# Mamba stage: GpSimd adds the squares of the four channel blocks before TensorE sums them over the channels

## The chip, the cores and the metric

The kernel runs on one core of a Trainium2 chip. Its five engines (TensorE, VectorE, ScalarE, GpSimd and SyncE, in the profile PE, DVE, ACT, POOL and SP) each work through an instruction stream of their own and wait for each other by semaphores. The metric is the device time of one execution in microseconds.

## The reference, cut to what matters

Two layers run one after the other: a Mamba block with a gated feed-forward part, a feed-forward part with looked-up weights, an attention part and a mixture of experts. The change touches the end of the Mamba block alone, the gated normalisation in front of the output projection. For 2 x 1024 tokens:

```python
def rmsnorm(x, w, eps=EPS):
    return x * jax.lax.rsqrt(jnp.mean(x * x, axis=-1, keepdims=True) + eps) * w
...
y = ssd_chunked(x_h * dt[..., None], dt * A, B_h, C_h)
y = y + Dp[None, None, :, None] * x_h
y = y.reshape(b, l, D_INNER)          # D_INNER = 512
y = rmsnorm(y * jax.nn.silu(z), norm_w)
return y @ out_proj_w                 # 512 x 256
```

The mean of the squares runs over 512 channels for each token.

## The kernel before

The 2048 tokens are 16 tiles of 128 tokens (`TILES`), in four groups of four (`TG`). In the Mamba stage a tile holds channels on the 128 partitions and tokens along the free dimension; the 512 channels are four blocks (`Z_BLOCKS`) of 128. So `gated`, `gated_hi`, `gated_lo` and `squares` are tiles of 128 x 4 x 128.

Each engine has a function of its own in `mamba_stage` with a loop `for n in range(TILES + 1)`, written out by hand (lines 1030, 1116, 1227 and 1337). In iteration n the engines make the state-space part of tile n and finish tile n - 1; they also project and convolve the blocks of the next group of tiles, one to three blocks for each n, while there is a next group (up to n = 12).

The end of tile n - 1 goes so. VectorE writes `gated` = y times the gate (line 1216, at the end of iteration n - 1). ScalarE copies it to `gated_hi` (1097, rounded for the fast matmul type) and squares it into `squares` (1098). GpSimd makes `gated_lo` = `gated` - `gated_hi` (1330). TensorE sums `squares` over the channels with a column of ones (1014), four matmuls for the four blocks into one column of PSUM bank 5; in full fp32 each has two passes in the trace, so 8 records for each tile. VectorE turns that column into `out_var` (1189), GpSimd raises it to the power -1/2, `out_root` (1326). TensorE multiplies `gated` with the output weights in three passes for each block (lines 54 to 56, 12 matmuls of 256 columns); VectorE scales the result by `out_root` and adds it to the stream `u_tok` (1195).

What sets the order around it:

- TensorE in iteration n: transposes (947) and scores (953) of tile n, decay rows (963), early projections (54 to 56 with `in`), the sum of squares (1014), the output matmuls, the mask (972), the skip term (985, into bank 5, after `out_var` has been read), values and state (993, 999, 1006), late projections.
- Output matmuls wait for their PSUM bank, and where the block that had it is a gate block, for VectorE's `zs` (1175), which stands behind `out_var` in VectorE's order in the iterations where that is so.
- VectorE: convolution taps (1156, three for each block) with the copy or clearing of three carried columns (1161 or 1159), `mixed` (1183), `out_var`, gates (1175), further taps, `u_tok` (1195), state (1206, 1210) and `gated`. In iterations with n % 4 = 3 the taps of the late block come after `mixed` and before `out_var`; otherwise before `mixed`.
- GpSimd: `gated_lo` (1330), `xdt_decayed` (1319, read by 1006), `steps` (1305, in every fourth iteration), `c_scaled` for the next tile (1312, read by 999), `out_root` (1326), and in the last iterations pieces of the feed-forward weights (1289, 1291, 1298).

The step that is changed is `output` in TensorE's function:

```python
pe.wait_ge(done["squares"], n + 1)
for m in range(Z_BLOCKS):
    last = pe.matmul(s.psum[:, 5, 0:1], squares[:, m, :], s.ones[:, 0:1], start=m == 0,
                     stop=m == Z_BLOCKS - 1)
last.then_inc(done["out_sums"], 1)
```

Of the kernel before, what the change touches and what calls it, by code (L numbers as in the profile page):

```python
# [10 lines left out]
ALU = mybir.AluOpType  # L11
# [15 lines left out]
Z_BLOCKS = INNER // P  # L27
# [673 lines left out]
def mamba_stage(nc, sems, mem, s, w, dma, u, ff, norm_next):  # L701
# [8 lines left out]
    def sem(what):  # L710
        return sems.enter_context(nc.semaphore(f"mamba_{what}"))

    def sb(what, shape, dt=F32):
        return mem.enter_context(nc.sbuf_tensor(f"mamba_{what}", shape, dt))
# [1 line left out]
    names = ("prep dt_rows dt_copied dt_product dt_biased dt_exp dt_log dt_log_in dt_done sums_ready sums_copied decay_rate "  # L716
             "projected evacuated conv_sum conv_tanh conv_done gate_tanh gate_done "
             "cum_ready cum_hi cum_done steps rows_ready masks masked row_exp leaves turned xb_copied mixed scores_ready c_scaled "
             "xdt_decayed skip_ready y_ready y_taken state_ready state_done gated_hi squares gated_lo out_sums out_var "
             "out_root out_done")  # L720

    done = {n: sem(n) for n in names.split()}
# [14 lines left out]
    xdt_decayed = sb("xdt_decayed", [P, HEADS, HEAD])  # L737
# [5 lines left out]
    gated_hi = sb("gated_hi", [P, Z_BLOCKS, P], F32R)  # L743
    gated_lo = sb("gated_lo", [P, Z_BLOCKS, P], F32R)
    squares = sb("squares", [P, Z_BLOCKS, P])
    out_var = sb("out_var", [P, 1])
# [33 lines left out]
    def bank_of(user):  # L780
        return s.psum[:, 6 + ring.index(user) % 2, :]
# [138 lines left out]
    def tensor(pe):  # L920
# [88 lines left out]
            last.then_inc(done["state_ready"], 1)  # L1009

        def output(n):
            pe.wait_ge(done["squares"], n + 1)
            for m in range(Z_BLOCKS):
                last = pe.matmul(s.psum[:, 5, 0:1], squares[:, m, :], s.ones[:, 0:1], start=m == 0,
                                 stop=m == Z_BLOCKS - 1)
            last.then_inc(done["out_sums"], 1)

            bank_free(pe, ("out", n))
            pe.wait_ge(done["gated_lo"], n + 1)
            for m in range(Z_BLOCKS):  # L1020
                last = three_passes(pe, bank_of(("out", n))[:, 0:D], pair_at((gated_hi, gated_lo), slice(None), m),
                                    pair_at(w["out"], slice(None), m), m == 0, m == Z_BLOCKS - 1)
            last.then_inc(done["out_sums"], 1)
# [120 lines left out]
    def vector(dve):  # L1144
# [53 lines left out]
        def take_values(n):  # L1198
            par, q = chunk_at(n)
            dve.wait_ge(done["y_ready"], n + 1)  # L1200
            if n % CHUNKS == CHUNKS - 1:
                dve.memset(state[:, :, :], 0.0)
                dve.wait_ge(done["state_ready"], 1 + n + 1)
                dve.drain().then_inc(done["state_done"], 1)
            else:
                dve.tensor_tensor(state[:, :, :], state[:, :, :],
                                  row_exp[:, n % 2, :, P - 1:P].to_broadcast([P, REP, HEAD]), ALU.mult)
                dve.drain()
                dve.wait_ge(done["state_ready"], 1 + n + 1)
                dve.tensor_tensor(state[:, :, :], state[:, :, :],  # L1210
                                  s.psum[:, 4, 256:512].rearrange("p (r d) -> p r d", r=REP),
                                  ALU.add).then_inc(done["state_done"], 1)

            dve.wait_ge(done["gated_lo"], n)
            dve.wait_ge(done["squares"], n)
            dve.tensor_tensor(gated[:, :, :], zs[:, par, :, q], s.psum[:, 5, :].rearrange("p (m q) -> p m q", q=P),
                              ALU.mult).then_inc(done["y_taken"], 1)

# [48 lines left out]
    def gpsimd(pool):  # L1267
# [35 lines left out]
        def make_steps(n):  # L1303
            pool.wait_ge(done["rows_ready"], 1 + n)
            pool.tensor_tensor(steps[:, :, :], cum_rows[:, n // QUADS:n // QUADS + 1, :].to_broadcast([P, HEADS, P]),
                               own_row[:, :].unsqueeze(2).to_broadcast([P, HEADS, P]), ALU.mult).then_inc(done["steps"], 1)
# [21 lines left out]
        def low_gated(n):  # L1328
            pool.wait_ge(done["gated_hi"], n + 1)
            pool.tensor_tensor(gated_lo[:, :, :], gated[:, :, :], gated_hi[:, :, :].bitcast(F32),  # L1330
                               ALU.subtract).then_inc(done["gated_lo"], 1)

        make_steps(0)
        scale_c(0)
        pool.tensor_tensor(skip_d[:, :, :], s.ident[:, :].unsqueeze(1).to_broadcast([P, REP, P]),
                           w["D"][:, :].unsqueeze(2).to_broadcast([P, REP, P]), ALU.mult).then_inc(done["skip_ready"], 1)
        for n in range(TILES + 1):
            closes = n % TG == TG - 1
            if n:
                low_gated(n - 1)  # L1340
            if n < TILES:
                decay_values(n)
            if (n + 2) % QUADS == 0 and n + 2 < TILES:
                make_steps(n + 2)
            if closes:
                take_root(n - 1)
            if n + 1 < TILES:
                scale_c(n + 1)
            if n and not closes:
                take_root(n - 1)  # L1350
            if n in FEED_AT:
                feed(FEED_AT[n])
            if n - 1 in FEED_AT:
                feed_down(FEED_AT[n - 1])
            if n == NORM_STATS:
                norm_next["roots"](pool, 0)
# [1603 lines left out]
```

## Time and profile before

| | us |
|---|---|
| median of 3 runs (1779.36 to 1780.88) | 1780.62 |
| profiled execution | 1774.34 |
| its span, first to last instruction | 1772.6 |
| TensorE busy in the span | 1580.7 (89%) |
| VectorE busy | 1212.2 (68%) |
| ScalarE busy | 981.2 (55%) |
| GpSimd busy | 625.0 (35%) |

The profiled execution is one run of the program; its span is the time from the first to the last instruction that the profiler recorded. Busy shares are means over the whole span. The 16 tiles of the Mamba stage lie between about 93 and 299 us of it. Times in the rows below are us from the start of the span, durations in us, and mean durations of groups in ns.

### The profile page before, as it was taken

Reading aid. Unit: us, or ns where it says so; the run is one execution under the profiler, and the core shown is the slowest. Engines: PE = TensorE matmul, PEld = TensorE weight load, DVE = VectorE, ACT = ScalarE, POOL = GpSimd, SP = SyncE. Lnnn points to the kernel's source line nnn. Section 1 sums busy time; section 2 is a strip of 40 time slices with the busy share of each in tenths; the row PEclk is TensorE's granted clock in tenths of the full one; section 3 lists DMA queues with packets and bytes.
Section 4 is the critical chain, followed back from the end, with each engine's and each line's share of the span. In section 5 each row is a group of like instructions: output and inputs, shape, how many; then the busy total and the mean of one; then the engine's idle time right before and its main releaser. Section 6 shows DMA issues by size and latency. Waiting matters only on the chain.

```text
span 1772.6 us, 30979 instructions
## 1 busy us (share of the span) xinstructions
PE 1580.7 (89%) x9482; PEld 1333.7 (75%) x9482; DVE 1212.2 (68%) x2679; ACT 981.2 (55%) x2094; POOL 625.0 (35%) x658
## 2 busy tenths in 40 slices
PE   3498998888999899999999988999999997988895
PEld 2366666777888788888888877788888886866784
DVE  6677654888856667666766674766666666768685
ACT  2465553555433566666666654656665665555453
POOL 5234355444334323322322222322223222545632
PEclk9799998999999999999999998999999999999998
DMA  4000011000100600000000000010000000232344
GB/s 114 1 1 1 1 48 60 19 12 7 22 1 1 162 25 25 24 0 24 24 24 0 6 19 25 1 36 14 24 24 13 11 24 7 80 119 71 116 137 137
DMA packets 78388, 64.60 MB, mean 36 GB/s; under 512 B 16656, under 2 KB 72704, under 8 KB 78288
## 3 DMA queue, kind: packets, MB, share of 16 engines
q1 hardware_dynamic: 74544, 53.08, 10.6%
q0 software_dynamic: 3744, 10.26, 1.6%
q8 instruction: 54, 0.88, 0.2%
q14 instruction: 46, 0.38, 0.1%
HBM read 44.89 MB, written 18.43 MB: 36 GB/s over the span
## 4 chain that ended last, share of the span: by engine, by line
PE 64%; DVE 18%; issue 6%; ACT 5%; DVEq 3%; POOL 3%; DMA 1%; POOLq 0%; ACTq 0%; SPq 0%
PE psum L54 10%; PE psum L55 9%; PE psum L56 9%; PE psum L1774 6%; PE psum L1787 4%; PE psum L1790 4%; PE psum L1788 4%; PE psum L1764 3%; PE psum L1766 3%; PE psum L1765 3%; DVE table_leaves L590 2%; DVE mamba_conv_sum L1156 2%; DVE attn_probs L1895 1%; DVE gated_hidden L463 1%; DVEq L459 1%
## 5 line engine op out<-in xcount | busy, mean ns | idle before, releaser
L1972 POOL TENSOR_SCALAR attn_probs<-attn_probs,attn_inverse 128x128 f32<-128x128 f32 (+7 forms) x256 | 191.6, 749 | 516.0 <-DVE attn_inverse L1923 515.8
L1845 ACT ACTIVATE attn_probs<-attn_probs,attn_neg_max 128x128 f32<-128x128 f32 (+7 forms) x256 | 198.5, 775 | 146.5 <-DVE attn_neg_max L1895 145.2
L1840 ACT ACTIVATE attn_pt_hi<-psum 128x512 fp32r<-128x512 f32 (+3 forms) x384 | 184.7, 482 | 162.4 <-PE psum L1774 162.2
L1891 DVE TENSOR_TENSOR attn_pt_lo<-psum,attn_pt_hi 128x512 fp32r<-128x512 f32 (+3 forms) x384 | 212.0, 553 | 43.5 <-ACT attn_pt_hi L1840 40.8
L1774 PE MATMUL psum<-ident,attn_probs 128*128 128x128 f32 x1152 | 191.9, 276 | 22.5 <-DVE x_tok L1931 11.8
L1895 DVE CUSTOM_DVE_ANT_0 attn_probs<-psum,attn_mask 128x128 f32<-128x128 f32 (+7 forms) x256 | 192.8, 754 | 13.6 <-PE psum L1766 4.7
L1787 PE MATMUL psum<-attn_pt_hi,attn_v_hi 128*128 128x512 f32 (+3 forms) x384 | 160.9, 419 | 22.3 <-DVE attn_pt_lo L1891 11.9
L1774 PEld LDWEIGHTS psum<-ident,attn_probs 128*128 128x128 f32 x1152 | 141.6, 141 | 48.1 <-DVE attn_pt_lo L1891 13.4
L1764 PE MATMUL psum<-attn_k_hi,attn_q_hi 128*128 128x512 f32 (+3 forms) x384 | 132.0, 344 | 3.7 <-DVE attn_neg_max L1895 3.5
L1790 PE MATMUL psum<-attn_pt_hi,attn_v_lo 128*128 128x512 f32 (+3 forms) x384 | 134.7, 351 | 0.0
L1788 PE MATMUL psum<-attn_pt_lo,attn_v_hi 128*128 128x512 f32 (+3 forms) x384 | 134.2, 349 | 0.0
L418 POOL TENSOR_TENSOR gated_h_lo<-gated_hidden,gated_h_hi 128x512 fp32r<-128x512 f32 x56 | 79.1, 1412 | 155.5 <-ACT gated_h_hi L403 155.5
L1765 PE MATMUL psum<-attn_k_lo,attn_q_hi 128*128 128x512 f32 (+3 forms) x384 | 131.8, 343 | 0.0
L1766 PE MATMUL psum<-attn_k_hi,attn_q_lo 128*128 128x512 f32 (+3 forms) x384 | 131.7, 343 | 0.0
L1965 POOL TENSOR_TENSOR attn_qkv_lo<-attn_qkv_raw,attn_qkv_hi 128x512 fp32r<-128x512 f32 x45 | 57.9, 1288 | 150.6 <-ACT attn_qkv_hi L1820 150.6
L54 PE MATMUL psum<-act_hi,attn_qkv_hi 128*128 128x512 f32 x256 | 104.0, 406 | 4.8 <-POOL attn_qkv_lo L1965 2.2
L56 PE MATMUL psum<-act_hi,attn_qkv_lo 128*128 128x512 f32 x256 | 102.6, 401 | 0.0
L55 PE MATMUL psum<-act_lo,attn_qkv_hi 128*128 128x512 f32 x256 | 102.4, 400 | 0.0
L1787 PEld LDWEIGHTS psum<-attn_pt_hi,attn_v_hi 128*128 128x128 f32 x384 | 73.7, 192 | 31.9 <-DVE attn_pt_lo L1891 16.5
L403 ACT ACTIVATE gated_h_hi<-gated_hidden 128x512 fp32r<-128x512 f32 x56 | 35.3, 630 | 107.2 <-DVE gated_hidden L463 107.2
L1888 DVE SCALAR_TENSOR_TENSOR attn_q_lo<-psum,attn_bias,attn_q_hi 128x512 fp32r<-128x512 f32 x64 | 48.1, 751 | 59.1 <-ACT attn_q_hi L1838 59.1
L1888 DVE SCALAR_TENSOR_TENSOR attn_k_lo<-psum,attn_bias,attn_k_hi 128x512 fp32r<-128x512 f32 x64 | 48.0, 749 | 58.5 <-ACT attn_k_hi L1838 58.3
(383 smaller groups left out, 4704.9 us busy)
## 6 DMA issues: line engine op xcount, KB each, us to landing
moe_xrow<-moe_slots_x SPq DMA_DIRECT2D x46, 129.0 KB, 2.1
moe_slots_x<-attn_z_raw SPq DMA_DIRECT2D x4, 1032.0 KB, 12.3
attn_qkv_raw<-in_L_attn_W_Q_dram SPq DMA_DIRECT2D x32, 128.0 KB, 2.2
attn_qkv_raw<-in_L_attn_W_K_dram SPq DMA_DIRECT2D x32, 128.0 KB, 2.6
attn_qkv_raw<-in_L_attn_W_V_dram SPq DMA_DIRECT2D x32, 128.0 KB, 2.6
attn_wo_raw<-in_L_attn_W_O_dram SPq DMA_DIRECT2D x16, 256.0 KB, 3.2
moe_weights_raw<-_L_ffn_gate_up_proj_dram SPq DMA_DIRECT2D x8, 512.0 KB, 4.8
x_in<-_attn_hidden_states_dram SPq DMA_DIRECT2D x4, 512.0 KB, 5.7
```

Source lines behind the costliest of these rows:

```text
L54: pe.matmul(out, s_hi, m_hi, start=start, stop=False)
L55: pe.matmul(out, s_hi, m_lo, start=False, stop=False)
L56: return pe.matmul(out, s_lo, m_hi, start=False, stop=stop)
L1764: pe.matmul(view[:, at:end], q_hi, k_hi, start=True, stop=False)
L1774: last = pe.transpose(s.psum[:, work_bank(e), lq * P:(lq + 1) * P], probs_block(e, TG * e["g"] + lq), s.ident[:, :])
L1787: pe.matmul(s.psum[:, 7, at:], v_hi, p_hi[:, at:], start=j == 0, stop=False, skip_group_check=True)
L1788: pe.matmul(s.psum[:, 7, at:], v_hi, p_lo[:, at:], start=False, stop=False, skip_group_check=True)
L1790: pe.matmul(s.psum[:, 7, at:], v_lo, p_hi[:, at:], start=False, stop=j >= TG * e["g"], skip_group_check=True).then_inc(summed, 1)
L1845: act.activation(probs_view(e), probs_view(e), ACT.Exp, bias=stat(neg_max, e), scale=-1.0, accum_out=stat(sums, e)).then_inc(exp_done, 1)
L1891: dve.tensor_tensor(lo, work_view(e), hi.bitcast(F32), ALU.subtract).then_inc(work_done, 1)
L1895: dve.tensor_tensor_reduce(probs_view(e), score_view(e), mask[:, (QT - 1 - e["t"]) * P:], -SCORE_SCALE, -MASKED, ALU.add, ALU.min, stat(ne ...
L1972: pool.tensor_scalar(probs_view(e), probs_view(e), stat(inverse, e), 1.0, ALU.mult, ALU.mult).then_inc(probs_ready, 1)
```

## The change

After ScalarE has squared a tile, GpSimd adds the four blocks of `squares` in two steps, in place: blocks 0 and 1 get blocks 2 and 3 added (128 x 256 elements), then, after a drain, block 0 gets block 1 added (128 x 128). TensorE waits for these adds in place of the squares, and sums block 0 alone. GpSimd does it right after `gated_lo`, ahead of `xdt_decayed`. VectorE waits for the adds, in place of the squares, before it writes the next `gated`.

```diff
         def output(n):
-            pe.wait_ge(done["squares"], n + 1)
-            for m in range(Z_BLOCKS):
-                last = pe.matmul(s.psum[:, 5, 0:1], squares[:, m, :], s.ones[:, 0:1], start=m == 0,
-                                 stop=m == Z_BLOCKS - 1)
-            last.then_inc(done["out_sums"], 1)
+            pe.wait_ge(done["added_squares"], n + 1)
+            pe.matmul(s.psum[:, 5, 0:1], squares[:, 0, :], s.ones[:, 0:1], start=True, stop=True).then_inc(done["out_sums"], 1)
...
             dve.wait_ge(done["gated_lo"], n)
-            dve.wait_ge(done["squares"], n)
+            dve.wait_ge(done["added_squares"], n)
...
+        def add_squares(n):
+            pool.wait_ge(done["squares"], n + 1)
+            pool.tensor_tensor(squares[:, 0:2, :], squares[:, 0:2, :], squares[:, 2:4, :], ALU.add)
+            pool.drain()
+            pool.tensor_tensor(squares[:, 0, :], squares[:, 0, :], squares[:, 1, :], ALU.add).then_inc(done["added_squares"], 1)
+
...
             if n:
                 low_gated(n - 1)
+                add_squares(n - 1)
             if n < TILES:
                 decay_values(n)
```

## Rows read from the trace of the kernel before

**Rows 1.** Table by stage, Mamba: busy us (instructions) of each engine.

```profile
100.00:300.00 200.00, 182.11 (x1134) 126.77 (x1133) 126.50 (x223) 107.65 (x257) 88.98 (x82) 0.96 0.04 11
```

**Rows 2.** Timeline, n = 13: start us, us, engine, line, operation [idle before <-releaser].

```profile
260.49 1.28 POOL L1330 TENSOR_TENSOR mamba_gated_lo<-mamba_gated,mamba_gated_hi 128x512 fp32r<-128x512 f32 x1 [3.13 <-ACT mamba_gated_hi L1097]
...
261.12 1.05 PE L1014 MATMUL psum<-ones,mamba_squares 128*128 128x1 f32 x8
...
261.72 1.07 POOL L1319 TENSOR_TENSOR mamba_xdt_decayed<-mamba_xb_tok,mamba_decay 128x512 f32<-128x512 f32 x1
...
262.04 0.36 PE L54 MATMUL psum<-out_hi,mamba_gated_hi 128*128 128x256 f32 x1
...
262.21 0.16 DVE L1189 TENSOR_SCALAR mamba_out_var<-psum 128x1 f32<-128x1 f32 x1 [0.28 <-PE psum L1014]
...
264.00 1.05 PE L985 MATMUL psum<-mamba_xbc,mamba_skip_d 128*128 128x128 f32 x8
```

**Rows 3.** GpSimd by form (count, busy us, mean ns, idle); then timeline, n = 12.

```profile
L501 POOL TENSOR_TENSOR in_lo<-in_raw,in_hi 128x256 fp32r<-128x256 f32 x10 | 7.2, 755 | 0.0
...
L1972 POOL TENSOR_SCALAR attn_probs<-attn_probs,attn_inverse 128x256 f32<-128x256 f32 x32 | 15.3, 478 | 18.3 <-DVE attn_inverse L1923 18.3
...
L1972 POOL TENSOR_SCALAR attn_probs<-attn_probs,attn_inverse 128x128 f32<-128x128 f32 x32 | 12.2, 380 | 108.6 <-DVE attn_inverse L1923 108.5
...
255.32 0.62 POOL L1289 CAST up_hi<-up_raw 128x512 fp32r<-128x512 f32 x1
...
256.09 1.27 POOL L1291 TENSOR_TENSOR up_lo<-up_raw,up_hi 128x512 fp32r<-128x512 f32 x1
```

**Rows 4.** Timeline, n = 15 and n = 16, GpSimd's split and the first output matmul.

```profile
283.62 1.26 POOL L1330 TENSOR_TENSOR mamba_gated_lo<-mamba_gated,mamba_gated_hi 128x512 fp32r<-128x512 f32 x1
...
285.03 0.40 PE L54 MATMUL psum<-out_hi,mamba_gated_hi 128*128 128x256 f32 x1 [2.77 <-POOL mamba_gated_lo L1330]
...
293.39 1.44 POOL L1330 TENSOR_TENSOR mamba_gated_lo<-mamba_gated,mamba_gated_hi 128x512 fp32r<-128x512 f32 x1 [3.79 <-ACT mamba_gated_hi L1097]
...
295.57 0.56 PE L54 MATMUL psum<-out_hi,mamba_gated_hi 128*128 128x256 f32 x1
```

**Rows 5.** Timeline, n = 3, beside VectorE's taps.

```profile
131.58 1.30 POOL L1330 TENSOR_TENSOR mamba_gated_lo<-mamba_gated,mamba_gated_hi 128x512 fp32r<-128x512 f32 x1 [6.29 <-ACT mamba_gated_hi L1097]
...
132.84 1.51 POOL L1319 TENSOR_TENSOR mamba_xdt_decayed<-mamba_xb_tok,mamba_decay 128x512 f32<-128x512 f32 x1
...
133.58 0.37 PE L54 MATMUL psum<-out_hi,mamba_gated_hi 128*128 128x256 f32 x1
...
136.14 1.13 PE L985 MATMUL psum<-mamba_xbc,mamba_skip_d 128*128 128x128 f32 x8 [0.44 <-DVE mamba_out_var L1189]
```

**Rows 6.** Timeline, n = 8.

```profile
197.81 1.28 POOL L1330 TENSOR_TENSOR mamba_gated_lo<-mamba_gated,mamba_gated_hi 128x512 fp32r<-128x512 f32 x1 [3.89 <-ACT mamba_gated_hi L1097]
...
200.76 0.37 PE L54 MATMUL psum<-out_hi,mamba_gated_hi 128*128 128x256 f32 x1
```

**Rows 7.** Timeline, n = 9.

```profile
212.04 1.50 POOL L1319 TENSOR_TENSOR mamba_xdt_decayed<-mamba_xb_tok,mamba_decay 128x512 f32<-128x512 f32 x1
...
214.16 0.15 DVE L1189 TENSOR_SCALAR mamba_out_var<-psum 128x1 f32<-128x1 f32 x1
...
214.97 0.39 PE L54 MATMUL psum<-out_hi,mamba_gated_hi 128*128 128x256 f32 x1 [1.30 <-DVE mamba_zs L1175]
```

**Rows 8.** Timeline of VectorE, n = 6, the copy of the carried columns.

```profile
172.64 0.87 DVE L1161 COPY mamba_conv_in<-mamba_conv_in 128x3 f32<-128x3 f32 x1
```

**Rows 9.** Timeline of TensorE, n = 5 and 6; then a table of windows (with PEclk).

```profile
160.66 0.39 PE L54 MATMUL psum<-out_hi,mamba_gated_hi 128*128 128x256 f32 x1 [2.08 <-DVE mamba_zs L1175]
...
175.67 0.39 PE L54 MATMUL psum<-out_hi,mamba_gated_hi 128*128 128x256 f32 x1 [2.08 <-DVE mamba_zs L1175]
...
160.66:162.64 1.98, 1.98 (x14) 1.79 (x15) 1.79 (x3) 0.00 (x0) 0.00 (x0) 1.00 0.04 8
...
175.67:179.05 3.38, 3.38 (x15) 2.92 (x16) 3.12 (x5) 0.00 (x0) 1.86 (x2) 0.54 0.00 0
```

More of the change, by code:

```diff
@@ L718, in mamba_stage @@
              "cum_ready cum_hi cum_done steps rows_ready masks masked row_exp leaves turned xb_copied mixed scores_ready c_scaled "
-             "xdt_decayed skip_ready y_ready y_taken state_ready state_done gated_hi squares gated_lo out_sums out_var "
+             "xdt_decayed skip_ready y_ready y_taken state_ready state_done gated_hi squares added_squares gated_lo out_sums out_var "
              "out_root out_done")
```

## The prediction

> **What bounds the kernel now.** I read the stage first, since the diff touches only the Mamba stage. The table by stage says that of the 200 us in which its 16 tiles run, TensorE (PE) is busy for 182 and GpSimd (POOL) for 89 [rows 1]. That share alone would say: give work from PE to POOL. It is an average, so I read one tile after the other in the timeline and looked in each for the last thing that TensorE's output matmuls (lines 54 to 56) wait for. n is the iteration of the loops; iteration n finishes tile n-1.
>
> The chain of waits names GpSimd for the last tiles, but GpSimd is idle there before every `gated_lo` (line 1330): it waits for ScalarE, ScalarE for the transposes, these for the state, the state for TensorE. The loop closes through TensorE in its program order: sum of squares (1014), 12 output matmuls, mask (972), skip term (985) and so on. So a TensorE that waits at line 1014 passes that wait on to everything behind it.
>
> **The price on TensorE that goes away.** At n = 13 the eight passes (four matmuls, each in two passes) start at 261.12 and the output matmuls at 262.04 [rows 2]: 0.92 us, 0.115 a pass. Six of eight go: 0.69 us a tile, 11.0 us in 16 tiles, if all of it lay on the path.
>
> **The price on GpSimd that comes.** The adds stand behind `gated_lo`. At n = 13 the instruction behind `gated_lo` (1319) starts 1.23 us after it [rows 2]. The first add has 128x256 elements with two inputs: the nearest row, a subtraction of that shape, has 0.755 us [rows 3]. The second, 128x128, has no row: 0.755 for 256 columns and 1.28 for 512 [rows 2, 3] make 0.525 for 256 more, so 0.755 - 0.26 = 0.49; the one-input row of that shape, 0.38, is the lower end, 0.755 the upper. Between them stands a drain: `up_hi` starts at 255.32, takes 0.62, and the instruction behind its drain starts at 256.09, a gap of 0.15 [rows 3]. From GpSimd's end to TensorE's start it is 0.15 (283.62 + 1.26 to 285.03) [rows 4]. So with S the start of `gated_lo`, line 1014 starts at S + 1.23 + 0.755 + 0.15 + 0.49 + 0.15 = S + 2.78, and after its two passes (0.23) the output matmuls start at S + 3.0.
>
> The GPSIMD Engine Reference of the Trainium skill (section Elementwise — side-by-side cycle accounting) gives about 2.6 cycles for each element of a two-input add at 1.2 GHz, an estimate by that page of 0.56 + 0.28 = 0.83 us for both adds, without their start. By it the sum below would be 0.41 us lower in each of eight tiles, 7.7 in place of 10.95; the row of 0.755 is a duration of the same shape, so I keep the row. The same page (section Engine selection) puts elementwise adds on VectorE and calls GpSimd some two times slower with two inputs, which speaks against the place chosen here.
>
> **Tile by tile.**
> - n = 12, 13, 14 (no projections left, nothing to hide in): the output matmuls start today at S + 1.55 [rows 2]; n = 12 and 14 have the same pattern. New: S + 3.0. Loss 1.45 each, 4.35.
> - n = 15 and 16: today at 285.03 with S = 283.62, and at 295.57 with S = 293.39 [rows 4]: S + 1.41 and S + 2.18. Losses 1.6, and 3.17 - 2.18 = 1.0, since `gated_lo` takes 1.44 there and not 1.28.
> - n = 3, 7, 11 (three convolution taps of VectorE run at the same time). GpSimd and VectorE get in each other's way here: line 1319 takes 1.51 us at n = 3 [rows 5] and 1.07 at n = 13 [rows 2], so it waits 0.44 for a tap. The first add begins at 132.84 + 0.44 = 133.28 and ends at 134.03; the next tap then holds the way until about 134.5; the second add ends at 135.0, line 1014 starts at 135.15, the output matmuls at 135.38, against 133.58 [rows 5]. From there to line 985 it is 264.00 - 262.04 = 1.96 us [rows 2]: 137.34 against 136.14 [rows 5], where today the wait is for `out_var` behind the taps. Loss 1.2 each, 3.6. Without the way of VectorE in it, line 1014 would start at S + 2.78, line 985 at 136.55, and the loss would be 0.4.
> - n = 4, 8: the output matmuls start 2.95 us after `gated_lo` [rows 6], new 3.0: nothing won, nothing lost.
> - n = 1, 2, 9, 10: TensorE waits anyway, for the gate `zs` behind `out_var` on VectorE: n = 9 has `out_var` at 214.16 and the output matmuls at 214.97 after 1.30 us of idle time [rows 7]. So the 0.69 us saved are worth nothing. Line 1319 starts at 212.04 and waits 0.43 [rows 7]; in its place the adds run from 212.47 to 213.22 and 213.37 to 213.86, line 1014 starts at 214.01, and `out_var` comes 1.09 - 6 x 0.115 = 0.40 later [rows 2]: 214.41, so 0.25 late. Four tiles: 1.0.
> - n = 5, 6: as before, but VectorE first copies the three carried columns (1161), and that copy takes 0.87 us since line 1319 is in its way [rows 8]. A first add of 0.755 lets it go 0.3 earlier than line 1319 with 1.06 does; the sum is there before `out_var` asks. Gain 0.3 each, -0.6.
>
> The other GpSimd work moves 1.4 us back in each tile: `xdt_decayed`, `steps`, `c_scaled`, `out_root`, the splits of the feed-forward weights. Each has more than that before its reader in the tiles that I followed; the least is at n = 2, where `steps` and `c_scaled` then fall on the taps. I cost it at nothing; with the cover gone it is at most the same 1.4 us, in that one tile. ScalarE and the DMA queues get nothing new. VectorE's new wait before `gated` (1215) asks for adds that lie ahead of the sum which `out_var` has already waited for.
>
> Sum: 4.35 + 2.6 + 3.6 + 0 + 1.0 - 0.6 = **10.95 us slower**.
>
> **The clock.** TensorE waits 2.08 us at n = 5 and at n = 6 [rows 9]. After the first, the 1.98 us from the output matmuls to line 985 have a granted clock of 1.00 (2.4 GHz), after the second the same work takes 3.38 us at 0.54 (mostly 1.2 GHz) [rows 9]: 1.4 us more. The change makes new waits of 2.1 to 2.4 us at n = 3, 7, 11, 12 and 13. One of two such waits ended in the low level, so two or three of five; but the low stretches of today (n = 6, 10 and 14) can also go, as what comes before them moves. I take one more than today: 1.4 us.
>
> The profiled execution takes 1774.34 us, of which 1772.6 are the span; 10.95 + 1.4 = 12.35 make it 1786.7. The median of the runs shown is 6.3 above the profiled time, 1780.62, and I put the same sum on it: **1793**. After the stage all engines start from the last `u_tok`, so nothing later takes the loss back.
>
> **Rivals.**
> - *The adds slip through.* VectorE's taps don't hold up the adds at n = 3, 7, 11 (0.4 and not 1.2 each), and the clock stays as it is: 10.95 - 2.4 = 8.55, **1789**. For it: only one of the two adds need meet a tap. Against it: the 1.51 us of line 1319 in the same place.
> - *The clock falls at all five new waits.* 10.95 + 5 x 1.4 = 17.95, **1798.6**. For it: n = 6. Against: n = 5.
> - *TensorE gets its passes back* (not slower). Where the squares are ready early, line 1014 is 0.69 us shorter on the path. Its place is n = 4 and 8, where the output matmuls follow line 1014 without a wait [rows 6], with n = 5 and 6: -0.69 x 2 - 0.6 = -2.0, **1778.6**; and up to -11.0 if every tile was bound so, 1769.6. It decides by the length of the adds: at n = 13 adds of no length at all give S + 1.23 + 0.15 + 0.23 = S + 1.61 against 1.55 today, since the output matmuls wait for `gated_lo` anyway. Each us of adds then costs a us in eight tiles; the balance is at about 0.25 us, and the rows say 1.4.
>
> **How the numbers follow.** Forecast 0.45, slip through 0.25, clock falls everywhere 0.20, passes come back 0.10. The first three are slower by over 0.2% (3.6 us, about what a measurement of this kernel can tell from no change): 0.90. Of the last, 0.06 are within 0.2% and 0.04 faster. The range: at the low end both adds at the one-input rows (0.478 and 0.38 [rows 3]; 0.39 less in eight tiles, 3.1), n = 1, 2, 9, 10 without loss (1.0), no hold-up at n = 3, 7, 11 (0.8 each, 2.4): 10.95 - 6.5 = 4.45, 1785. At the high end the clock at all five and 0.3 us more for the adds in eight tiles: 17.95 + 2.4 = 20.3, 1801.
>
> **What would show it.** In the profile after, line 1014 has 32 matmul records, not 128, and its idle time names GpSimd's add; the output matmuls start about 3.0 us after `gated_lo` at n = 12 to 14; the time from one `gated_lo` to the next grows by 1.45 there, by 1.2 at the tiles n = 3, 7, 11 and by nothing at n = 4 and 8; the rest of the kernel keeps its length. I am wrong if line 1014 does not wait at n = 12 to 14, if the adds take well under 1 us together, or if the granted clock moves more than two tiles' worth.

## The result, and the profile after

| | before | after |
|---|---|---|
| median, us | 1780.53 (4 runs, 1779.36 to 1780.88) | 1801.07 (4 runs, 1796.0 to 1805.38) |
| profiled execution, us | 1774.34 | 1797.17 |
| its span, us | 1772.6 | 1795.4 |
| mean granted clock in the span | 0.968 | 0.961 |
| GpSimd busy, us | 625.0 | 649.4 |

The changed kernel is slower, by a ratio of 1.0115 (95% interval 1.0081 to 1.015), 20.5 us at the medians. The forecast was 1793.0 with a range of 1785 to 1801: the sign is right, and the time lies just outside the range.

The table by stage answers to [rows 1]. Its columns: the stretch, its length, then busy us (instructions) of PE, PEld, DVE, ACT and POOL, PEclk, the DMA share and GB/s.

```profile
100.00:322.50 222.50, 188.07 (x1041) 126.97 (x1040) 133.60 (x225) 108.95 (x257) 112.46 (x114) 0.89 0.03 10
```

The stretch ends 1.4 us behind the last tile, as that of [rows 1] does, and is 22.5 us longer. TensorE is busy for 6 us more than the 182.11 of [rows 1], with 93 matmul records fewer. The work that is left took longer: PEclk, the granted clock as a share of full speed, is 0.89 in place of 0.96. That column is the first sign of what the forecast missed.

The timeline at n = 13 answers to [rows 2].

```profile
274.47 1.28 POOL L1327 TENSOR_TENSOR mamba_gated_lo<-mamba_gated,mamba_gated_hi 128x512 fp32r<-128x512 f32 x1 [4.71 <-ACT mamba_gated_hi L1094]
275.70 0.74 POOL L1332 TENSOR_TENSOR mamba_squares<-mamba_squares 128x256 f32<-128x256 f32 x1
276.58 0.46 POOL L1334 TENSOR_TENSOR mamba_squares<-mamba_squares 128x128 f32<-128x128 f32 x1
...
277.09 0.59 PE L1013 MATMUL psum<-ones,mamba_squares 128*128 128x1 f32 x2 [1.92 <-POOL mamba_squares L1334]
...
277.54 0.56 PE L54 MATMUL psum<-out_hi,mamba_gated_hi 128*128 128x256 f32 x1
...
281.12 1.92 PE L985 MATMUL psum<-mamba_xbc,mamba_skip_d 128*128 128x128 f32 x8
```

Before, line 1014 started 0.63 us after `gated_lo`, and its matmuls had not waited (the weight load ahead of them had, 0.36 us for ScalarE's `squares`). Now the sum (line 1013 here) starts 2.62 us after it, and TensorE has stood idle for 1.92 us until GpSimd's second add ended (276.58 + 0.46 = 277.04). The last line shows the second price: the eight passes of the skip term take 1.92 us, where they took 1.05 [rows 2]. The table of windows has the granted clock of these two stretches, before and then after (stretch, length, TensorE's busy us and matmuls, PEclk, DMA share, GB/s):

```profile
264.00:265.05 1.05, 1.05 (x11) 1.00 0.00 0
...
281.12:283.04 1.92, 1.92 (x11) 0.50 0.00 0
```

The same work ran in the lower of TensorE's two clock levels (1.2 and 2.4 GHz).

The timeline at n = 3, where VectorE's taps run beside the adds, answers to [rows 5].

```profile
134.19 1.29 POOL L1327 TENSOR_TENSOR mamba_gated_lo<-mamba_gated,mamba_gated_hi 128x512 fp32r<-128x512 f32 x1 [5.17 <-ACT mamba_gated_hi L1094]
...
135.45 1.17 POOL L1332 TENSOR_TENSOR mamba_squares<-mamba_squares 128x256 f32<-128x256 f32 x1
...
136.76 0.73 POOL L1334 TENSOR_TENSOR mamba_squares<-mamba_squares 128x128 f32<-128x128 f32 x1
...
137.54 0.38 PE L1013 MATMUL psum<-ones,mamba_squares 128*128 128x1 f32 x2 [1.99 <-POOL mamba_squares L1334]
...
139.73 1.05 PE L985 MATMUL psum<-mamba_xbc,mamba_skip_d 128*128 128x128 f32 x8
```

The adds take 1.17 and 0.73 us here, 0.74 and 0.46 at n = 13. TensorE waits about as long as at n = 13 (1.99 us), but line 985 takes 1.05 us, no more than before (1.13, [rows 5]): this wait had no price in the clock.

The view of one source line has the new wait in all (count, min/median/max in ns, first and last start; then what its idle time waited for, in us). It adds up the idle time of weight loads and of matmuls, which pass at the same time: in each of the 16 tiles both wait. The matmuls' share of the 57.4 us is 25.1 us in 16 waits, the longest 5.45 us (n = 15).

```profile
L1013 PE MATMUL psum<-ones,mamba_squares x32: 250/271/373, 107.6 to 317.9; 128*128 128x1 f32 x32
...
  POOL mamba_squares L1334: 57.4, 32
```

To see where the time went I cut the stage at the start of each `gated_lo`, which gives 16 intervals (n = 1 to 16, the last to the start of the last `u_tok`), and read TensorE's granted clock in each. The view is the table of windows, TensorE alone: stretch, length, busy us (matmuls), PEclk, DMA share, GB/s. Of after, n = 3, 7, 11, 12 and 13:

```profile
134.19:146.24 12.05, 10.06 (x67) 1.00 0.00 0
...
191.07:204.66 13.59, 11.59 (x67) 0.87 0.00 1
...
248.84:262.46 13.62, 11.63 (x67) 0.87 0.04 4
262.46:274.47 12.01, 9.58 (x59) 0.86 0.47 173
274.47:287.88 13.41, 10.97 (x59) 0.75 0.01 1
```

Of before, n = 10 to 13:

```profile
224.84:240.22 15.38, 14.09 (x79) 0.89 0.00 1
240.22:251.34 11.12, 10.69 (x73) 1.00 0.06 6
251.34:260.49 9.15, 8.63 (x65) 1.00 0.63 224
260.49:270.02 9.53, 8.62 (x65) 1.00 0.00 0
```

At n = 11 to 13 the intervals grow by 2.50, 2.86 and 3.88 us, where 1.2, 1.45 and 1.45 were forecast, and at each the clock is lower than before. n = 3 and n = 7 do the same work: without a fall of the clock the interval is 12.05, with one 13.59. The 16 intervals are 195.03 us before (103.56 to 298.59) and 216.83 after (104.27 to 321.10). These 21.8 us, with 0.7 ahead of the first tile and 0.3 behind the stage, make the 22.8 between the spans; the profiled execution of before is 6.2 us under its median and that of after 3.9 under, so this pair lies further apart than the medians.

### The profile page after: what moved, and what is told of

It reads as the page before. It is cut to its first block, busy times and chain, and to the rows that moved or that the text cites. A ratio compares the mean times of both kernels' runs of the same rounds, so it can differ in the third digit from the quotient of the medians.

```text
span 1795.4 us, 30835 instructions
## 1 busy us (share of the span) xinstructions
PE 1583.7 (88%) x9386; PEld 1330.7 (74%) x9386; DVE 1219.8 (68%) x2679; ACT 982.0 (55%) x2094; POOL 649.4 (36%) x690
## 3 DMA queue, kind: packets, MB, share of 16 engines
q1 hardware_dynamic: 74544, 53.08, 10.3%
## 4 chain that ended last, share of the span: by engine, by line
PE 64%; DVE 16%; issue 6%; ACT 5%; POOL 3%; DVEq 3%; DMA 1%; POOLq 1%; SPq 0%; ACTq 0%
PE psum L54 10%; PE psum L56 10%; PE psum L55 10%; PE psum L1778 6%; PE psum L1791 4%; PE psum L1794 3%; PE psum L1792 3%; PE psum L1768 3%; PE psum L1770 3%; PE psum L1769 3%; DVE table_leaves L590 2%; DVE attn_probs L1899 1%; POOL mamba_gated_lo L1327 1%; DVE gated_hidden L463 1%; PE psum L985 1%
## 5 line engine op out<-in xcount | busy, mean ns | idle before, releaser
L1778 PE MATMUL psum<-ident,attn_probs 128*128 128x128 f32 x1152 | 191.0, 275 | 22.5 <-DVE x_tok L1935 11.8
```

Source lines behind the costliest of these rows:

```text
L1778: last = pe.transpose(s.psum[:, work_bank(e), lq * P:(lq + 1) * P], probs_block(e, TG * e["g"] + lq), s.ident[:, :])
```

## Experiments

**Theories.** A: the wait for GpSimd's adds, in front of the output matmuls, costs its length tile by tile, as in the forecast's sum, and besides lets TensorE's clock fall, at a price that the forecast sized too small. B: the wait costs its length only, and the rest is something else: GpSimd's added work pushes its other products late, or contention. C: the six passes saved are worth something that the wait hides. Each kernel is compared with the kernel before on the same chip.

### The change again (c1_change_again)

> The changed kernel once more, unaltered, as the yardstick. Theory A (the clock): in the first profile the Mamba stage is 22.5 us longer, and in eight more tiles than before the granted clock of TensorE is under 1; each such tile costs about 1.4 us, so about 11 us are the wait for the adds and 11 the clock. Then runs differ from each other as their clock does: 1796 to 1805 us, the longer ones at the lower granted clock. Theory B (the wait alone: GpSimd's adds hold up TensorE and, through the way that GpSimd and VectorE share, the taps): the clock is a side show, and runs of equal clock differ as much.

Measured: 1792.94 us (5 runs, 1791.05 to 1799.99) against 1776.18 (26 runs, 1773.35 to 1783.69), a ratio of 1.0087 (1.0055 to 1.0118), 16.8 us at the medians. The kernel before is 4.35 us faster on this chip than in the first comparison, so the absolute times expected for c1, c2, c4 and c6, which ran on it too, lie some us too high. The runs stand in the order of their mean granted clock, from 1791.05 us at 0.966 to 1799.99 at 0.958, as theory A has it. (The expectation counts eight more tiles at a lower clock in the first profile; the windows give seven, twelve against five.) The stage took 213.67 us. The low level came at n = 1, 5, 6, 7, 9, and 12 to 16, not at 10 and 11 this time. So how often the clock falls differs from run to run in one kernel; a single profile can't size it.

### The change with its waits filled (c2_change_filled)

Ahead of the wait for the adds TensorE does matmuls of 384 columns into a part of PSUM bank 5 that is written anew before it is read.

```diff
+        def keep_busy(count):
+            for i in range(count):
+                pe.matmul(s.psum[:, 5, P:], w["out"][0][:, 0, 0:P], w["out"][0][:, :, :].rearrange("p m d -> p (m d)")[:, 0:3 * P], start=False, stop=True,
+                          skip_group_check=True)
         def output(n):
+            taps = (n + 1) % TG in (1, 2) and n + 1 < CHUNKS + 4
+            pe.wait_ge(done["squares"], n + 1)
+            keep_busy(5 if taps else 1 if (n + 1) in (4, 8) else 9)
             pe.wait_ge(done["added_squares"], n + 1)
```

> The change, with TensorE kept busy while it waits for the adds: 5 matmuls of 384 columns on other data (9 where it waits 2 us, 1 at n = 4 and 8) into columns of bank 5 that are overwritten later. The wait is as long as before, only not idle. Theory A: the granted clock stays at 1 in n = 1, 5, 7, 9, 11 and mostly in n = 12 to 14; the time falls by 7 to 12 us against the change, to 1787 to 1794. Theory B: as the change, 1796 to 1805, or longer by what the filling overshoots.

Measured: 1782.2 us (10 runs, 1780.52 to 1783.37), a ratio of 1.0024 (1.0008 to 1.004): 10.7 us less than the change itself on the same chip, inside the 7 to 12 expected, with every wait still in place. The windows at n = 11 to 15:

```profile
239.11:251.15 12.04, 11.60 (x76) 1.00 0.04 3
251.15:261.62 10.47, 9.79 (x68) 1.00 0.54 200
261.62:272.47 10.85, 9.76 (x68) 1.00 0.01 2
272.47:286.21 13.74, 11.68 (x76) 1.00 0.00 1
286.21:297.41 11.20, 6.96 (x46) 0.85 0.00 0
```

The clock is 1.00 in 15 of 16 intervals. At n = 12 the timeline shows that the fillers (line 1015) end before the adds do and are not what TensorE waits for:

```profile
251.79 1.84 PE L1015 MATMUL psum<-out_hi 128*128 128x384 f32 x9
253.78 0.38 PE L1023 MATMUL psum<-ones,mamba_squares 128*128 128x1 f32 x2 [0.15 <-POOL mamba_squares L1344]
254.02 0.37 PE L54 MATMUL psum<-out_hi,mamba_gated_hi 128*128 128x256 f32 x1
...
255.97 1.05 PE L985 MATMUL psum<-mamba_xbc,mamba_skip_d 128*128 128x128 f32 x8
```

Useless work gives back 10.7 of the 16.8 us. These fillers also stand in the six tiles (n = 1, 2, 5, 6, 9 and 10) where TensorE waits in the kernel before too, so how much of the 10.7 us is the change's own is only known beside the kernel before with its waits filled (c3 and c9).

### The adds without TensorE waiting for them (c4_adds_unwaited)

The adds are 240 and 120 columns wide in place of 256 and 128. VectorE's wait for them, ahead of the next `gated`, stays.

```diff
+    spare = sb("spare", [P, 2, 120])
...
-            pe.wait_ge(done["added_squares"], n + 1)
-            pe.matmul(s.psum[:, 5, 0:1], squares[:, 0, :], s.ones[:, 0:1], start=True, stop=True).then_inc(done["out_sums"], 1)
+            pe.wait_ge(done["squares"], n + 1)
+            for m in range(Z_BLOCKS):
+                last = pe.matmul(s.psum[:, 5, 0:1], squares[:, m, :], s.ones[:, 0:1], start=m == 0,
+                                 stop=m == Z_BLOCKS - 1)
+            last.then_inc(done["out_sums"], 1)
...
-            pool.tensor_tensor(squares[:, 0:2, :], squares[:, 0:2, :], squares[:, 2:4, :], ALU.add)
+            pool.tensor_tensor(spare[:, :, :], squares[:, 0:2, 0:120], squares[:, 2:4, 0:120], ALU.add)
             pool.drain()
-            pool.tensor_tensor(squares[:, 0, :], squares[:, 0, :], squares[:, 1, :], ALU.add).then_inc(done["added_squares"], 1)
+            pool.tensor_tensor(spare[:, 0, :], spare[:, 0, :], spare[:, 1, :], ALU.add).then_inc(done["added_squares"], 1)
```

> GpSimd makes the two adds in the same place, 120 of 128 columns wide, into a buffer that nobody reads; TensorE sums the four blocks as before and waits for the squares only. What is left is the adds' own price: GpSimd's later work and the way that it shares with VectorE. Theory A: TensorE waits no longer than before, so 1779 to 1783. Theory B: a good part of the loss stays, 1788 or more.

Measured: 1775.26 us (10 runs, 1770.16 to 1782.19), a ratio of 0.9982 (0.9964 to 1.0). GpSimd does almost the same work in the same place, here at n = 1:

```profile
105.25 1.14 POOL L1336 TENSOR_TENSOR mamba_spare<-mamba_squares 128x240 f32<-128x240 f32 x1
106.53 0.44 POOL L1338 TENSOR_TENSOR mamba_spare<-mamba_spare 128x120 f32<-128x120 f32 x1
```

Yet nothing is lost over the ten runs, though the profiled one is the slowest of them (1782.19), with the clock low at n = 1, 2, 5, 6, 10, 13 and 15. Theory B's first half falls: what GpSimd does behind the adds has room. At a full clock in both kernels its largest traces are n = 12 and n = 7 (11.52 us against 11.17). The window at n = 12, against 9.15 us before:

```profile
254.98:264.52 9.54, 8.61 (x65) 1.00 0.59 216
```

The loss comes from TensorE's waiting for the adds.

### One block, no adds (c6_one_block)

```diff
-            pe.wait_ge(done["added_squares"], n + 1)
+            pe.wait_ge(done["squares"], n + 1)
             pe.matmul(s.psum[:, 5, 0:1], squares[:, 0, :], s.ones[:, 0:1], start=True, stop=True).then_inc(done["out_sums"], 1)
...
-            dve.wait_ge(done["added_squares"], n)
+            dve.wait_ge(done["squares"], n)
...
                 low_gated(n - 1)
-                add_squares(n - 1)
```

> No adds and no wait for them: TensorE sums only the first of the four blocks (the mean square leaves three blocks out), six of eight passes go. By the tile sum of the prediction: 0.69 us less at n = 4 and 8 and up to 0.2 at n = 12 to 14, nothing elsewhere: 1778 to 1780. Theory A allows for the opposite: the 0.69 us become idle time of TensorE at n = 1, 2, 5, 6, 9 and 10, where it waits anyway, and if the clock falls there that is up to 1.4 us each, 1781 to 1787. Theory B: 1778 to 1780, no more tiles at the low clock.

Measured: 1777.41 us (10 runs, 1773.4 to 1780.76), a ratio of 0.9989 (0.9972 to 1.0006). This is theory C at its best: the six passes gone and nothing in their place (three of the four blocks are left out of the mean square, so the output is not the reference's). The intervals get shorter at n = 4 and n = 8 only in a way that counts, by 0.68 and 0.67 us. Before, then here:

```profile
142.72:155.50 12.78, 12.78 (x83) 1.00 0.01 3
197.81:210.58 12.77, 12.77 (x83) 1.00 0.00 1
...
145.92:158.02 12.10, 12.10 (x77) 1.00 0.01 3
201.60:213.70 12.10, 12.10 (x77) 1.00 0.00 0
```

At the intervals with the same clock in both kernels, n = 3, 7, 9, 11 and 13 stay within 0.02 us and n = 12 gains 0.13. TensorE's busy share in [rows 1] made the passes look like the price; on the path they are worth about 1.5 us, too little for the interval of the ratio to show.

### The kernel before, its own waits filled (c3_before_filled)

The same fillers, into bank 4, in the gaps that the kernel before has itself.

```diff
+        def keep_busy(count, tile):
+            pe.wait_ge(done["xb_copied"], min(tile + 2, TILES))
+            for i in range(count):
+                pe.matmul(s.psum[:, 4, P:], w["out"][0][:, 0, 0:P], w["out"][0][:, :, :].rearrange("p m d -> p (m d)")[:, 0:3 * P],
+                          start=False, stop=True, skip_group_check=True)
+        IDLE = {1: 5, 2: 5, 5: 8, 6: 8, 9: 5, 10: 5, 15: 12}
...
             last.then_inc(done["out_sums"], 1)
+            keep_busy(IDLE.get(n + 1, 0), n)
...
             if n == TILES:
+                keep_busy(8, n)
                 norm_next["turn"](pe, 0, NORM_BANK)
```

> The kernel before, with TensorE kept busy where it waits idle in its own stage: matmuls of 384 columns into free columns of bank 4, 5 or 8 of them behind the sum of squares at n = 1, 2, 5, 6, 9, 10, 12 at n = 15, and 8 ahead of the transposes at n = 16. Nothing else changes. Theory A (the clock decides what an idle wait costs, and it falls by chance in these tiles in the kernel before too): the clock stays at 1 there, the time is that of the fastest runs of before or below, 1767 to 1774 against 1776 to 1780, with less spread. Theory B (waits cost what they last): the time of before, or some us more where the filling overshoots.

Measured: 1772.38 us (6 runs, 1771.18 to 1774.92) against 1778.25 (21 runs, 1775.32 to 1784.86), a ratio of 0.9957 (0.9941 to 0.9974). It beats both the kernel before and the change. Its windows at n = 11 to 15 are the other half of the comparison with c2:

```profile
237.47:248.60 11.13, 10.70 (x73) 1.00 0.05 7
248.60:257.74 9.14, 8.62 (x65) 1.00 0.63 223
257.74:267.27 9.53, 8.62 (x65) 1.00 0.01 2
267.27:280.87 13.60, 12.63 (x76) 0.81 0.00 1
280.87:289.86 8.99, 8.94 (x61) 0.90 0.01 3
```

The clock is 1.00 in all intervals but n = 14 and 15. Both kernels filled show what the waits cost without the clock; filled against not filled shows what the clock costs (all in us, from the profiled runs):

| n | forecast | c2 - c3 | PEclk after | after - c2 | before - c3 |
|---|---|---|---|---|---|
| 1 | 0.25 | 0.18 | 0.89 | 1.57 | -0.02 |
| 2 | 0.25 | 0.16 | 1.00 | -0.02 | 0.01 |
| 3 | 1.2 | 0.90 | 1.00 | 0.01 | 0.00 |
| 4 | 0 | -0.06 | 1.00 | -0.01 | 0.01 |
| 5 | -0.3 | -0.34 | 0.90 | 1.58 | -0.02 |
| 6 | -0.3 | -0.33 | 0.89 | 1.62 | 1.56 |
| 7 | 1.2 | 0.90 | 0.87 | 1.52 | 0.00 |
| 8 | 0 | -0.06 | 1.00 | 0.00 | 0.00 |
| 9 | 0.25 | 0.13 | 0.89 | 1.58 | 0.02 |
| 10 | 0.25 | 0.15 | 0.89 | 1.59 | 1.60 |
| 11 | 1.2 | 0.91 | 0.87 | 1.58 | -0.01 |
| 12 | 1.45 | 1.33 | 0.86 | 1.54 | 0.01 |
| 13 | 1.45 | 1.32 | 0.75 | 2.56 | 0.00 |
| 14 | 1.45 | 0.14 | 0.88 | 1.07 | 0.00 |
| 15 | 1.6 | 2.21 | 0.72 | 0.97 | 0.78 |
| 16 | 1.0 | 0.90 | 0.73 | 1.42 | 1.28 |
| sum | 10.95 | 8.4 | | 18.6 | 5.2 |

8.4 us of wait and 18.6 - 5.2 = 13.4 us of clock make the 21.8 us of the stage. Up to n = 13 the clock is 1.00 in both filled kernels, so those rows are free of it.

These are four profiled runs. The medians of whole runs divide the loss otherwise: c2 is 6.0 us above the kernel before and c3 5.9 below it, which makes 11.9 us of wait (9.3 by c9, which is 3.3 below), and leaves 4.9 (7.4 by c9) of the 16.8 us of c1 for the clock. Each is measured against the kernel before on its own chip.

### The waits kept, the passes put back (c5_four_passes_filled)

c2, with block 0 summed four times, so that line 1013 has its eight passes again:

```diff
-            pe.matmul(s.psum[:, 5, 0:1], squares[:, 0, :], s.ones[:, 0:1], start=True, stop=True).then_inc(done["out_sums"], 1)
+            for m in range(Z_BLOCKS):
+                last = pe.matmul(s.psum[:, 5, 0:1], squares[:, 0, :], s.ones[:, 0:1], start=True, stop=True)
+            last.then_inc(done["out_sums"], 1)
```

> The filled change (c2), but TensorE makes four matmuls on block 0 in place of one, each starting anew, so that the sum stays the same: the wait for the adds without the passes saved. With the clock out of the way the prediction's sum stands: 0.69 us more in each of the eight tiles n = 3, 7, 11 to 16, where line 1013 is on the path, and at n = 4 and 8: 5.5 to 7 us above the filled change, 1787 to 1790. If passes of one column cost nothing on the path: as the filled change, 1781 to 1783.

Measured: 1798.73 us (4 runs, 1791.63 to 1801.62), a ratio of 1.0107 (1.0081 to 1.0134), above the 1787 to 1790 that was expected. Against c2 the intervals grow by 0.66 to 0.69 us at n = 3, 4, 7, 8, 11 and 12, which is the 0.69 of the forecast, but by only 0.28 and 0.31 at n = 13 and 14. They also grow by 0.65 and 0.69 at n = 1 and 9 and by 0.35 and 0.37 at n = 5 and 6, where I had costed the passes at nothing: there `out_var` is late behind the adds and the passes stand in front of it. And the clock fell at n = 2, 10 (0.89, some 2.3 us longer each) and 15 (0.74) in the profiled run; the other three runs have lower mean clocks still (0.965 to 0.969 against 0.974). So the passes saved do count once the wait is there, but only as a discount on it; c6 shows that without the wait they hardly do (1.5 us). How the rest of the miss divides stays open: three of the four runs have no trace.

### The sum behind the output matmuls (c8_sum_behind)

The adds stay, but TensorE does the output matmuls first, in the tiles where `out_var` is not what the gate waits behind:

```diff
         def output(n):
-            pe.wait_ge(done["added_squares"], n + 1)
-            pe.matmul(s.psum[:, 5, 0:1], squares[:, 0, :], s.ones[:, 0:1], start=True, stop=True).then_inc(done["out_sums"], 1)
+            def sum_squares():
+                pe.wait_ge(done["added_squares"], n + 1)
+                pe.matmul(s.psum[:, 5, 0:1], squares[:, 0, :], s.ones[:, 0:1], start=True, stop=True).then_inc(done["out_sums"], 1)
+            behind = n + 1 > CHUNKS + 3 or (n + 1) % TG not in (1, 2)
+            if not behind:
+                sum_squares()
...
             last.then_inc(done["out_sums"], 1)
+            if behind:
+                sum_squares()
...
-            dve.wait_ge(done["out_sums"], 2 * n + 1)
+            behind = n + 1 > CHUNKS + 3 or (n + 1) % TG not in (1, 2)
+            dve.wait_ge(done["out_sums"], 2 * n + (2 if behind else 1))
```

> The change, with the sum of squares moved behind the output matmuls in TensorE's order at n % 4 = 3 and 0 and from n = 12 on, where nothing that the output matmuls wait for stands behind the sum (VectorE's order stays). The adds then run beside the output matmuls. If TensorE's order made the loss there, the wait at line 1013 goes at these tiles: the output matmuls start at S + 1.4 to 1.6, line 985 about as before, 0.2 us late; with it the clock of n = 7, 11, 12 and 13: 1776 to 1783, of which the tiles n = 1, 2, 5, 6, 9 and 10 keep their chance of the low clock. If the adds themselves hold up the rest (VectorE's taps, GpSimd's later work), 1788 or more.

Measured: 1780.0 us (10 runs, 1773.86 to 1782.43) against 1778.25, a ratio of 0.9996 (0.9978 to 1.0013). The timeline at n = 12:

```profile
250.51 1.27 POOL L1334 TENSOR_TENSOR mamba_gated_lo<-mamba_gated,mamba_gated_hi 128x512 fp32r<-128x512 f32 x1 [3.94 <-ACT mamba_gated_hi L1100]
...
251.93 0.36 PE L54 MATMUL psum<-out_hi,mamba_gated_hi 128*128 128x256 f32 x1 [0.71 <-POOL mamba_gated_lo L1334]
...
252.62 0.47 POOL L1341 TENSOR_TENSOR mamba_squares<-mamba_squares 128x128 f32<-128x128 f32 x1
...
253.44 0.28 PE L1014 MATMUL psum<-ones,mamba_squares 128*128 128x1 f32 x2
...
254.06 1.13 PE L985 MATMUL psum<-mamba_xbc,mamba_skip_d 128*128 128x128 f32 x8
```

The second add ends at 253.09, while TensorE works on the output matmuls; the sum starts at 253.44 without a wait. Both prices go, as the windows at n = 12 and 13 show (9.15 and 9.53 us before, 12.01 and 13.41 in the change):

```profile
250.51:260.11 9.60, 8.04 (x59) 1.00 0.59 216
260.11:269.70 9.59, 7.99 (x59) 1.00 0.01 2
```

About 0.4 us stay at n = 7 and 12 (11.57 and 9.60 against 11.17 and 9.15), as in c4. At n = 1, 2, 5, 6, 9 and 10 the sum is still in front and still waits some 1.0 us; at n = 2 and 9, at a full clock in both kernels, that costs 0.15 and 0.10. Same adds, same passes, another place: with c4 this shows that the loss is the wait's place in TensorE's order. At n = 4 and 8 the passes come back here (12.12 and 12.13 us against 12.78 and 12.77).

### The same, filled (c7_sum_behind_filled)

c8 and the fillers of c3 together.

> The sum moved behind the output matmuls as in c8, and TensorE kept busy in its idle time as in c3. Theory A: both losses gone, 1768 to 1775, at or below the kernel before. Theory B: as c8, 1776 to 1783 or more.

Measured: 1776.43 us (10 runs, 1775.03 to 1780.51), a ratio of 0.9984 (0.997 to 0.9999): below the kernel before, but above the 1768 to 1775 of theory A and at the low end of what I had put down for theory B, and less than c3 gains. In the profiled run the clock still fell at n = 13 (0.84, 10.82 us against 9.59 in c8) and 15 (0.71): the fillers are placed for the gaps of the kernel before. The adds with their best place don't beat the kernel before with the same fillers (c3, 0.9957), and do as well as c9 (0.9979).

### More fillers in the kernel before (c9_before_filled_more)

c3, and three more such matmuls at the end of n = 12, 13 and 14:

```diff
                 values_and_state(n)
+                if n >= CHUNKS + 4 and n + 1 < TILES:
+                    bank_free(pe, ("out", n))
+                    for i in range(3):
+                        pe.matmul(bank_of(("out", n))[:, 0:3 * P], w["out"][0][:, 0, 0:P],
+                                  w["out"][0][:, :, :].rearrange("p m d -> p (m d)")[:, 0:3 * P],
+                                  start=False, stop=True, skip_group_check=True)
```

> The kernel before, filled as in c3, and beside it three matmuls of 384 columns at the end of n = 12, 13 and 14 into the PSUM bank that the next output matmuls will start anew, where TensorE waits 0.5 to 0.9 us for the state and the granted clock of n = 14 fell in the filled kernel too (0.81). Theory A: the clock stays at 1 at n = 14, 1.4 us less than c3 in the runs where it fell there: 0.994 to 0.996 of before. Theory B (the stalls there are VectorE's, the clock follows from elsewhere): as c3, 0.9957 of before, or longer by what the filling overshoots, 0.3 us in each of three tiles.

Measured: 1774.51 us (12 runs, 1773.51 to 1777.14) against 1777.82 (17 runs), a ratio of 0.9979 (0.9968 to 0.9991), where theory A had 0.994 to 0.996 and theory B 0.9957 or a little more. Windows at n = 13 to 16, and the whole stage:

```profile
257.94:267.47 9.53, 9.34 (x68) 1.00 0.01 2
267.47:279.94 12.47, 11.79 (x83) 1.00 0.00 1
279.94:288.20 8.26, 7.64 (x57) 1.00 0.01 3
288.20:292.12 3.92, 3.55 (x30) 1.00 0.00 0
104.22:292.12 187.90, 182.33 (x1179) 1.00 0.04 12
```

The clock is full in all of the stage, which takes 187.90 us against 195.03 before. Against this one as the base, c2's price of the waits is 198.25 - 187.90 = 10.35 us (with n = 15 of c2 at 0.85). The clock did what theory A said, the time did not. The whole run is no better than c3: from the end of the stage to the end of the span it is 1481.5 us here, 1479.4 in c3, 1474.0 in the kernel before and 1474.3 in the change (1474.1 to 1479.4 in the other profiles). Part of a shorter stage did not arrive at the end. Between the same two instructions of VectorE, some 243 us behind the stage, the kernel before takes 81.1 us at a clock of 1.00 (542.02 to 623.13), c3 and c9 82.1 at 0.98 (538.54 to 620.62, 535.98 to 618.10). Three to four us more stand in the mixture of experts near the end of the run: 36.9 us before (1665.97 to 1702.91), 40.1 in c3 (1663.49 to 1703.55) and 41.0 in c9 (1662.86 to 1703.81), at nearly the same mean clock (0.91, 0.91 and 0.92); why, these runs don't show.

## Why the prediction was wrong

**The place and the sign were right.** Line 1013 waits for GpSimd's second add in all 16 tiles, and taking the wait away (c4) or moving it behind other work (c8) takes the loss away. In the profiled pair the rest of the kernel kept its length, as forecast (1474.0 and 1474.3 us); that it always does so, c3 and c9 deny.

**The sum of the tiles was nearly right.** Forecast 10.95; in the profiles 8.4 with both kernels filled, 10.35 against the fuller filled one, and 9.3 to 11.9 by the medians of these kernels. By whole runs at one mean clock it is the same size: four runs of c2 at 0.971 have 1780.52 to 1782.56 us, the two of the kernel before at 0.971 on that chip 1773.35 and 1773.63, so 6.9 to 9.2. By its steps:

- *The adds.* 0.74 and 0.46 us against 0.755 and 0.49; the gap for the drain 276.58 - 275.70 - 0.74 = 0.14 against 0.15; from the end of the add to TensorE 0.05 against 0.15. So the sum starts at S + 2.62 and not S + 2.78, and n = 12 and 13 lost 1.33 and 1.32 where 1.45 stood. The estimate from the GPSIMD Engine Reference of the Trainium skill (section Elementwise — side-by-side cycle accounting), 0.56 + 0.28 us without their start, is nearly a third below the measured 1.20; the row of the same shape was the better source.
- *The taps* (n = 3, 7, 11). The contention is there: with their waits the adds take 1.17 and 0.73 us, where the forecast has 1.19 (132.84 to 134.03) and 0.82 (134.18 to 135.0). The sum starts at S + 3.35 (137.54 - 134.19), forecast S + 3.57; the loss is 0.90, forecast 1.2.
- *n = 1, 2, 9, 10 and 5, 6.* 0.13 to 0.18 for 0.25, and -0.34 and -0.33 for -0.3. *n = 4, 8.* -0.06 for 0.
- *n = 14 to 16.* Together 3.25 for 4.05; c3 runs n = 14 at a lower clock than c2 does, which makes this one too small. Against c9 it is 5.11, too large by the low clock of c2 at n = 15.

**The step that failed is the clock**: "I take one more than today: 1.4 us". Measured in the profiled pair it is 13.4 us. Over whole runs it is less sure: with the wait's price of 9.3 to 11.9 us taken off the 16.8 (c1) and 20.5 us between the medians, about 5 to 11. Each of these is over three times the forecast, and the prediction's own sign of being wrong, "if the granted clock moves more than two tiles' worth" (2.8 us), came true. In the profiles three things went into it.

- The new waits cost more falls than one. Of n = 3, 7, 11, 12 and 13 four fell in the first profile (1.52 + 1.58 + 1.54 + 2.56 = 7.2 us) and three in c1; none of the five did in the kernel before, in c6 or in c8, and in c4, where the adds are there but TensorE doesn't wait for them, n = 13 alone did. So n = 13 can fall without the new wait. I had judged five waits by two examples [rows 9], and set against them falls that might go away; n = 6, 10 and 14 to 16 all stayed in the first profile.
- A fall is not always 1.4 us. It is 1.5 to 1.6 at most tiles; n = 13, with a clock of 0.75, cost 2.56.
- At n = 1, 5 and 9 the clock fell in the first profile and not in the profile of before: 4.7 us. TensorE waits there in the kernel before too, 1.30 us for `zs` at n = 1 (2.08 at n = 5); in the change the wait is in two parts, 1.01 us for the adds and 0.84 for `zs` (1.01 and 1.15 at n = 5). There the low level comes and goes: of the six such tiles (n = 1, 2, 5, 6, 9, 10) it was at two in before and c8, four in c6, five in c4, five and four in the two profiles of the change. c4 has five and loses nothing, so these runs do not show that the change makes them likelier. The forecast had no term for tiles whose clock differs from run to run. The other 1.4 us are at n = 14 to 16.

**The rivals.** The one that came nearest is "the clock falls at all five new waits", 1798.6. Its number is in part luck: its 7.0 us for five tiles stand against 7.2 at four of them in the first profile, and it has nothing for the other 6 us. "The adds slip through" is out: the adds took 1.17 and 0.73 us beside the taps, and those tiles lost 0.90 us each where it had 0.4. "TensorE gets its passes back" named the right places, n = 4 and 8 (c6 and c8: about 0.65 each), but in the change the adds take the gain away there, as the forecast said (c2 - c3: -0.06).

**The base.** The profiled execution of before (1774.34) lies at the fast end of what the kernel does (1773.35 to 1784.86 in the later comparisons), so 13.4 us of clock is the price against a run with few falls of it. Putting the sum on the median was right; the width of the range had to hold that spread too, and its upper end, 1801, had the clock at five tiles and nothing for the other eleven.

**Left open.** Why the wait of 1.99 us at n = 3 had no fall in either profile of the change, that of 2.00 at n = 7 one in both, and that of 1.99 at n = 11 one in the first alone; why a part of c3's and c9's gain went in the mixture of experts; and how large the clock's share of the loss is over many runs, since only one run of each kernel has a trace (two of the change).

## What to carry to other kernels

Moving work from the engine that bounds to an idle one turns busy time into a wait if the result is needed at once: cost the length of that wait at each place, and then cost it again as clock, with falls counted over several profiles and not one. Put the dependent step behind work that doesn't need it (c8), which here took the whole loss away. Where TensorE must wait, useless matmuls into a PSUM region that nobody reads can be worth more than the work saved: 10.7 us in the change, and 0.43% (c3) or 0.21% (c9) in the kernel before with nothing else changed.

## What the runs showed of the hardware

- The time of a run goes with its mean granted clock. On one chip the kernel before has 1782.3 to 1783.48 us at a mean granted clock of 0.964 (4 runs) and 1773.35 to 1773.63 at 0.971 (2 runs). Most filled kernels spread less: c2 2.9 us over 10 runs, c3 3.7 over 6, c9 3.6 over 12, against 10.3 over 26 runs of the kernel before; but c5, filled too, spread 10.0 over 4.
- The same pattern with the same wait of 1.99 us can end in either level: the interval n = 11 of the change took 13.62 us at 0.87 in one profile and 12.04 at 1.00 in the other.
- A two-input add on GpSimd took 0.74 us for 256 columns and 0.46 for 128 (n = 13); beside VectorE's taps 1.17 and 0.73 (n = 3).
